# Expert choice: constant tables on GpSimd one block earlier, first selection round on the PSUM logits, the first part's weight shift on GpSimd

## The chip, the cores and the metric

One core of a Trainium2 chip runs the whole program. The metric is the device time of one execution in microseconds (us). TensorE is PE in the profile (PEld is its weight load), VectorE is DVE, ScalarE is ACT, GpSimd is POOL and SyncE is SP.

## The reference, cut to what matters

Two transformer layers over x of 4 x 1024 tokens with 256 features. The change lies in the feed-forward part of the first layer, a mixture of experts in which each expert chooses its tokens. Its input xf is the modulated layer norm of x:

```python
logits = xf @ Wr.T                       # T = 4096 tokens, E = 48 experts
vals, idx = jax.lax.top_k(logits.T, cap) # cap = 128 tokens of each expert
w = jax.nn.softmax(vals, axis=-1)
xg = xf[idx]
h = gelu(einsum('ecd,esdm->ecsm', xg, W1) + b1)   # S = 4 blocks, M = 256
y = einsum('ecsm,esmk->ecsk', h, W2) + b2
y = y.reshape(E, cap, D) * w[..., None]
out = zeros.at[idx.reshape(-1)].add(y.reshape(-1, D))
```

## The kernel before, in words

`front` (the first attention) comes first, then `expert_choice`, then `performer` and `networks` (the second layer). `expert_choice` has two blocks with a barrier of all engines between them.

**First block (lines 670 to 810).** Eight groups of 512 tokens. DVE takes the layer norm's statistics (L105 to L111), POOL the power -1/2 (`rsqrt_rows`, L116, one instruction a group, with a wait for DVE's `var_ready` ahead of it), DVE the shift (L697) and ACT and DVE the normalised rows (L727, L701). PE transposes them, ACT modulates (L736), PE transposes back, ACT copies (L754), SP stores to `h_dram` (L667). PE multiplies with the router (L789) into `lists_ps`: three parts of 16 experts, each with 8 lists of 512 logits an expert, so that a part fills 128 partitions. At the end DVE copies part 0 to SBUF (L718) and ACT parts 1 and 2 (L772); SP waits for its last stores (L669). Then the barrier.

**Second block.** A part's choice goes through these steps, all on part 0 before the first expert and on parts 1 and 2 between the experts:

- `rounds` (L1037 to L1040, DVE): 16 rounds, each with MAX8, the indices of the eight and their replacement by a lowest value; the 16th has no replacement. They give `top`, the 128 best of each list in order.
- `turn_top`, `send_lists`, `send_pairs`, `send_edge`, `rank` (PE) with `turn_back`, `sort` and `counts` between them (DVE): a merge of the 8 lists that finds the smallest kept value and each list's offset in its expert's result.
- `placed` and `move(moved)` (L1125, L1126, DVE): shifts each list's indices by its offset in seven steps of 1, 2, 4, ... 64 places. A step is two instructions: multiply by one minus a bit, then multiply the shifted list by the bit and add. `join_indices` (L1308, PE) adds the lists of an expert, `indices` (L1145, DVE) writes `index`, and POOL gathers rows of `h_dram` for the first five experts (`gather`, L916, L908, L919).
- `weights_in`, `move(moved_w)` (DVE), `join_weights` (L1312, L1313, PE), `weights` (L1150, L1151, DVE): the same for the softmax weights.

DVE's order by hand is: the tables (L1189 to L1201: `by_expert`, `same`, `picks`, `sign`), `rounds(0, 0, 16)`, the merge, `move(moved)`, `indices(0)`, `move(moved_w)`, `rounds(1, 0, 8)` (eight rounds of part 1 ahead of the loop), `weights(0)`, and then the loop over experts with `add(e)` (L1158, adds b2 to the result) and two rounds of a later part behind it. POOL's order is: `ranks_i`, `ranks`, `shifts`, `rows_i`, `before` (L941, waits for DVE's `same`), sums of weights for the second layer (L948), five gathers, and then per expert a scatter (L930) and the gather five ahead. PE's order is: the folding of the second layer's weights (L1353 to L1387), the merge of part 0, `join_indices`, `join_weights`, `turn(0)` (L1318, transposes the gathered rows), `up(0)` (L1327), `turn(1)`, and then for each expert e: `up(e + 1)` with `back(e - 1)` (L1349) after its second of four s, `turn(e + 2)`, `down(e)` (L1341). So `back(0)` stands in the middle of `up(2)` and waits for `add(0)`. SP loads an expert's weights into a ring of eight; the load for expert e + 8 waits for `add(e)`.

`Steps` (v, m) gives each instruction a semaphore; calling it also waits for that semaphore on the same engine, `mark` doesn't wait.

Of the kernel before, what the change touches and what calls it, by code (L numbers as in the profile page):

```python
# [28 lines left out]
NG = NT // G  # L29
E, S, M = 48, 4, 256  # L30
KS = D // S
CAP = int(1.5 * T / E)
# [583 lines left out]
def expert_choice(nc, mk, g, a):  # L616

    with ExitStack() as ctx:
# [7 lines left out]
        lists = t.sb("lists", [P, PHASES, GT])  # L626
        h_dram = nc.dram_tensor("h_dram", (T, D), F32, kind="Internal").ap()
# [16 lines left out]
        with ExitStack() as c3:  # L644
# [13 lines left out]
            wrT_blank = mk.sem("ec_wrT_blank")  # L658
            h_out = [mk.sem("ec_h_out0"), mk.sem("ec_h_out1")]
            with nc.Block() as block:  # L660
# [10 lines left out]
                @block.gpsimd  # L671
                def _(pool):
                    pool.memset(wrT[:], 0.0).then_inc(wrT_blank, 1)
                    for n in range(NG):
                        pool.wait_ge(var_ready, n + 1)
                        if n >= 2:
                            pool.wait_ge(shift_ready, n - 1)
                        rsqrt_rows(pool, rstd[:, n % 2], var[:, n % 2], g.minus_half, G, rstd_ready)

                @block.vector  # L680
                def _(dve):
# [36 lines left out]
                    dve.tensor_copy(lists[:, 0, :], lists_ps[:, 0, :]).then_inc(lists_out, 1)  # L718
# [96 lines left out]
        with ExitStack() as c2:  # L815
# [13 lines left out]
            top, at, at_f = t.sb("top", [P, CAP]), t.sb("at", [P, CAP], U32), t.sb("at_f", [P, CAP])  # L829
            picks, topT, order, kept = t.sb("picks", [P, 2, HALF]), t.sb("topT", [P, HALF]), t.sb("order", [HALF, 2, P]), t.sb("kept", [HALF, P])  # L830
            edge_row, edge, stat, pos = t.sb("edge_row", [EP, 2]), t.sb("edge", [P, 2]), t.sb("stat", [P, 3]), t.sb("pos", [P, 7])
            off, shifts, bits_u, bits = t.sb("off", [P, 1], U32), t.sb("shifts", [P, 7], U32), t.sb("bits_u", [P, 7], U32), t.sb("bits", [P, 2, 7])
            rows_i, sign_i, sign = t.sb("rows_i", [P, 1], I32), t.sb("sign_i", [P, 1], I32), t.sb("list_sign", [P, 1])
            ranks_i, ranks, keep, ex = t.sb("ranks_i", [P, P], I32), t.sb("ranks", [P, P]), t.sb("keep", [P, P]), t.sb("top_ex", [P, P])
            moved = t.sb("moved_list", [P, 2, P])
            moved_w = t.sb("moved_weights", [P, 2, P])
            same, before, by_expert = t.sb("same", [P, P]), t.sb("before", [P, PHASES, P]), t.sb("by_expert", [P, EP])
# [7 lines left out]
            of_pair = lambda ap, i: ap.rearrange("p (q i e) -> p i q e", i=2, e=EP)[:, i]  # L845
# [15 lines left out]
            own, same_ready, tables, befores = mk.sem("top_dve"), mk.sem("same_ready"), mk.sem("pick_tables"), mk.sem("list_befores")  # L861
            found, top_turned, topT_ready, lists_sent, edged, edge_sent = (
                mk.sem("top_found"), mk.sem("top_turned"), mk.sem("topT_ready"), mk.sem("lists_sent"), mk.sem("top_edged"), mk.sem("edge_sent"))
            picked, sorted_lists, pairs_sent = mk.sem("picked"), mk.sem("sorted_lists"), mk.sem("pairs_sent")
# [4 lines left out]
            with nc.Block(no_gpsimd_drain=True) as block:  # L869
# [34 lines left out]
                def _(pool):  # L904
# [22 lines left out]
                    def scatter(e):  # L927
# [103 lines left out]
                def _(dve):  # L1031
# [62 lines left out]
                    def placed(p):  # L1094
# [3 lines left out]
                        if p == 0:  # L1098
                            dve.wait_ge(tables, 5)
# [101 lines left out]
                    v(dve.tensor_scalar(sign[:], sign[:], -2.0, 1.0, ALU.mult, ALU.add))  # L1201
                    rounds(0, 0, CAP // TOP)
# [70 lines left out]
                def _(pe):  # L1273
                    def turn_top(p):
                        pe.wait_ge(found, p + 1)
                        pe.wait_ge(picked, 1)
# [20 lines left out]
                    def rank(p):  # L1297
                        pe.wait_ge(counted, p + 1)
                        if p == 0:
                            pe.wait_ge(tables, 5)  # L1300
                        else:
                            pe.wait_ge(befores, p)
# [93 lines left out]
                    join_weights(0)  # L1396
# [1491 lines left out]
```

## Time and profile before

| what | us |
|---|---|
| runs of the kernel before | 1605.09, 1602.79, 1597.62 (median 1602.79) |
| the profiled execution, its own time | 1605.74 |
| its span | 1604.0 |
| PE busy | 1475.6 (92%) |
| DVE busy | 1157.0 (72%) |
| ACT busy | 695.4 (43%) |
| POOL busy | 540.5 (34%) |

The span runs from the first to the last instruction of the profiled execution; 1.7 us of its time lie around it. Times in the rows below are us from the span's start. The first block of `expert_choice` lies from 100 to 145, the choice of part 0 from 145 to 214, the expert loop from there to 495. In a row of the timeline the first number is the start and the second the time to the end of the merged instructions; a bracket at the end gives the engine's idle time ahead of the row and what ended it (a name with q is that engine's sequencer).

### The profile page before, as it was taken

The numbers are of one execution on the slowest core, as the hardware profiler recorded it, in microseconds if no ns is written. First come the engines' busy times: TensorE is split into PE (matmuls) and PEld (weight loads), VectorE is DVE, ScalarE is ACT, GpSimd is POOL, SyncE is SP. The second block draws the span as 40 slices with busy tenths as digits, with TensorE's granted clock in tenths as the row PEclk, the third lists the DMA queues.
The fourth block names the chain that finished last, engine by engine and source line by source line (L and its number), as shares of the span: only waits on it lengthen the run. The fifth ranks groups of instructions, "written<-read, shape, count | busy, mean of one in ns | idle before, by whom it ended". The sixth has DMA issues, their size and how long they took to land. (4 is left out here: it accounts for less than half of the span.)

```text
span 1604.0 us, 23600 instructions
## 1 busy us (share of the span) xinstructions
PE 1475.6 (92%) x8679; PEld 1216.3 (76%) x8679; DVE 1157.0 (72%) x2287; ACT 695.4 (43%) x1297; POOL 540.5 (34%) x529
## 2 busy tenths in 40 slices
PE   8887559999994799999998999999999999989997
PEld 7444458999993566666646888888887989979996
DVE  6576795774104887888647878787886888999995
ACT  1135124555553222222223333333347767767774
POOL 2412025555652222222310220000005555557666
PEclk9889679999997999999999999999999999999999
DMA  6547829999973111111014000000203000000001
GB/s 210 205 144 243 272 59 269 272 291 275 289 192 91 53 40 40 40 40 40 27 53 132 1 27 27 27 27 27 66 14 125 14 27 14 1 1 28 27 15 40
DMA packets 121538, 151.62 MB, mean 95 GB/s; under 512 B 13344, under 2 KB 89672, under 8 KB 120400
## 3 DMA queue, kind: packets, MB, share of 16 engines
q1 hardware_dynamic: 107632, 128.63, 24.5%
q0 software_dynamic: 9216, 12.59, 4.3%
q10 hardware_dynamic: 4576, 8.90, 1.6%
q8 instruction: 69, 1.13, 0.3%
q14 instruction: 45, 0.37, 0.1%
HBM read 116.50 MB, written 33.60 MB: 94 GB/s over the span
## 5 line engine op out<-in xcount | busy, mean ns | idle before, releaser
L2555 POOL TENSOR_TENSOR ff_hid_lo<-ff_hid,ff_hid_hi 128x512 fp32r<-128x512 f32 x128 | 173.6, 1359 | 160.4 <-ACT ff_hid_hi L2470 159.0
L1327 PE MATMUL h_ps<-xT,w 128*128 128x128 f32 x1536 | 204.1, 287 | 1.1 <-ACT xT L967 1.1
L1327 PEld LDWEIGHTS h_ps<-xT,w 128*128 128x128 f32 x1536 | 191.2, 199 | 9.5 <-issue 9.5
L2807 PE MATMUL ff_down<-ff_w_hi,ff_hid_hi 128*128 128x256 f32 x512 | 146.5, 286 | 7.0 <-POOL ff_hid_lo L2555 4.5
L2808 PE MATMUL ff_down<-ff_w_lo,ff_hid_hi 128*128 128x256 f32 x512 | 144.9, 283 | 0.0
L2809 PE MATMUL ff_down<-ff_w_hi,ff_hid_lo 128*128 128x256 f32 x512 | 144.9, 283 | 0.0
L1441 PE MATMUL k_ring<-w_hi,hT_hi 128*128 128x512 f32 x256 | 118.8, 464 | 9.6 <-DVE hT_lo L1653 3.7
L1877 PE MATMUL k_acc<-wide_rows,hk 128*128 128x512 f32 x256 | 119.7, 599 | 2.5 <-ACT wide_rows L1807 2.5
L1158 DVE TENSOR_TENSOR yT<-yT_ps,b2T 128x256 f32<-128x256 f32 x48 | 20.4, 425 | 133.2 <-PE yT_ps L1341 131.0
L2253 PE MATMUL q_out_ps<-kv_sums,wide_rows 128*128 128x256 f32 x512 | 115.5, 379 | 0.0
L1441 PE MATMUL q_ring<-w_hi,hT_hi 128*128 128x512 f32 x256 | 108.8, 425 | 4.7 <-PEq L99 2.7
L1798 ACT ACTIVATE k_squares<-k_ring 128x1024 f32<-128x1024 f32 x32 | 32.8, 1024 | 181.2 <-PE k_ring L1443 181.2
L2807 PEld LDWEIGHTS ff_down<-ff_w_hi,ff_hid_hi 128*128 128x128 f32 x512 | 97.9, 191 | 14.4 <-POOL ff_hid_lo L2555 6.8
L2793 PE MATMUL ff_ring<-ff_rowsT_hi,ff_w_hi 128*128 128x512 f32 x256 | 102.9, 402 | 4.8 <-DVE ff_hid L2647 2.8
L2253 PEld LDWEIGHTS q_out_ps<-kv_sums,wide_rows 128*128 128x128 f32 x512 | 96.3, 190 | 13.2
L973 ACT ACTIVATE act_h<-h_ps,b1T 128x128 f32<-128x128 f32 x384 | 104.1, 392 | 0.6 <-PE h_ps L1327 0.6
L2794 PE MATMUL ff_ring<-ff_rowsT_lo,ff_w_hi 128*128 128x512 f32 x256 | 102.2, 399 | 0.0
L1443 PE MATMUL k_ring<-w_hi,hT_lo 128*128 128x512 f32 x256 | 102.1, 399 | 0.0
L1442 PE MATMUL k_ring<-w_lo,hT_hi 128*128 128x512 f32 x256 | 101.9, 398 | 0.0
L2795 PE MATMUL ff_ring<-ff_rowsT_hi,ff_w_lo 128*128 128x512 f32 x256 | 101.0, 395 | 0.0
L2808 PEld LDWEIGHTS ff_down<-ff_w_lo,ff_hid_hi 128*128 128x128 f32 x512 | 97.9, 191 | 4.0
L1443 PE MATMUL q_ring<-w_hi,hT_lo 128*128 128x512 f32 x256 | 100.8, 394 | 0.0
(468 smaller groups left out, 3519.9 us busy)
## 6 DMA issues: line engine op xcount, KB each, us to landing
w<-in_L_ffn_W_dram SPq DMA_DIRECT2D x48, 1024.0 KB, 5.9
w<-in_L_ffn_W_dram SPq DMA_DIRECT2D x48, 256.0 KB, 8.2
expert_sum_dram<-f_zero SPq DMA_DIRECT2D x8, 1024.0 KB, 14.9
x<-in_L_attn_x_dram SPq DMA_DIRECT2D x4, 1024.0 KB, 12.6
h_dram<-hg SPq DMA_DIRECT2D x8, 512.0 KB, 3.7
h_dram<-hk SPq DMA_DIRECT2D x8, 512.0 KB, 5.9
hq<-h_dram SPq DMA_DIRECT2D x8, 512.0 KB, 4.3
y_dram<-hq SPq DMA_DIRECT2D x8, 512.0 KB, 2.9
```

The lines of the kernel that those rows point to most:

```text
L973: last = act.activation(act_h[:, e % 2, s * KD + c, :], h_ps[:, e % 2, s * KD + c, :], ACT.Gelu, bias=b1T[:, e * S + s, c:c + 1])
L1327: last = pe.matmul(h_ps[:, e % 2, s * KD + c, :], w1[:, ring_slot(e % RING), s, k, c::KD], xT[:, e % 2, k, :], start=(k == 0), stop=(k == ...
L1441: pe.matmul(out, x[0], w[0][:, cols], start=start, stop=False)
L1443: return pe.matmul(out, x[1], w[0][:, cols], start=False, stop=stop)
L1877: last = pe.matmul(acc[:, k, cols], hk[:, n % KV_RING, j, k * P:(k + 1) * P], dash[:, n % 2, j, cols], start=(j == 0), stop=(j == G - 1))
L2253: last = pe.matmul(out_ps[:, i % 2, 0:D], qnT[:, i % 2, c, :], kv_out(i // TB)[:, c, :], start=(c == 0), stop=(c == CH - 1))
L2555: pool.tensor_tensor(hid_lo[:, m % PARTS, :], hid[:, m % WHOLES, :], hid_hi[:, m % PARTS, :].bitcast(F32), ALU.subtract).then_inc(part_low, 1)
L2793: pe.matmul(slot(u), high[:, d, cols], x[n % 2][:, d, :], start=(d == 0), stop=False)
L2794: pe.matmul(slot(u), high[:, d, cols], x_low[n % 2][:, d, :], start=False, stop=False)
L2807: pe.matmul(into, hid_hi[:, m % PARTS, tile], high[:, c, :], start=(c == 0 and j % 2 == 0), stop=False)
L2808: pe.matmul(into, hid_hi[:, m % PARTS, tile], low[:, c, :], start=False, stop=False)
L2809: last = pe.matmul(into, hid_lo[:, m % PARTS, tile], high[:, c, :], start=False, stop=(c == CF - 1 and j % 2 == 1))
```

## The change

The tables that DVE made after the barrier are made by POOL in the first block, one piece after each group's `rsqrt_rows`. DVE no longer copies part 0 of the logits: it does the first of the 16 rounds straight from PSUM, and the replacement writes the SBUF copy. The second block begins with `rounds(0, 1, 15)`. The shift of part 0's weights goes from DVE to POOL, behind the five gathers, with three instructions a step for two. PE's `join_weights(0)` goes from ahead of `turn(0)` to behind `up(1)` and `turn(2)` in the loop's first pass. The moved tiles are allocated one level further out.

```diff
@@ first block, gpsimd @@
+                    m = Steps(pool, made)
+                    def tables(n):
+                        if n == 0:
+                            m.mark(pool.memset(same[:], 0.0))
+                            m.mark(pool.memset(sign[:], 1.0))
+                            m(pool.memset(stat[:], 1.0))
+                        if n < NG - 1:
+                            lists_of = [q for q in range(LISTS) if q % (NG - 1) == n]
+                            for q in lists_of:
+                                m(pool.affine_select(out=same[:].rearrange("p (n e) -> p n e", e=EP), in_=same[:].rearrange("p (n e) -> p n e", e=EP),
+                                                     compare_op=ALU.not_equal, fill=1.0, base=-EP * q, pattern=[[0, LISTS], [-1, EP]],
+                                                     channel_multiplier=1))
+                                if q:
+                                    m(pool.affine_select(out=sign[:], in_=sign[:], compare_op=ALU.is_ge, fill=1.0 - 2.0 * (q % 2), base=EP * q - 1,
+                                                         pattern=[[0, 1]], channel_multiplier=-1))
+                        if n == NG - 1:
+                            m.mark(pool.affine_select(out=before[:, 0], in_=same[:], compare_op=ALU.is_ge, fill=0.0, base=-1,
+                                                      pattern=[[EP, LISTS], [0, EP]], channel_multiplier=-1))
+                            m(pool.tensor_copy(by_expert[:], same[:, 0:EP]))
+                        if n in (3, 4):
+                            m(pool.tensor_copy(picks[:, n - 3, :].rearrange("p (q e) -> p q e", e=EP), of_pair(g.ident[:], n - 3)))
...
                         rsqrt_rows(pool, rstd[:, n % 2], var[:, n % 2], g.minus_half, G, rstd_ready)
+                        tables(n)
@@ first block, vector @@
-                    dve.tensor_copy(lists[:, 0, :], lists_ps[:, 0, :]).then_inc(lists_out, 1)
+                    v(dve.max(top[:, 0:TOP], lists_ps[:, 0, :]))
+                    v(dve.max_index(at[:, 0:TOP], top[:, 0:TOP], lists_ps[:, 0, :]))
+                    dve.match_replace(lists[:, 0, :], top[:, 0:TOP], lists_ps[:, 0, :], LOWEST).then_inc(lists_out, 1)
@@ second block, gpsimd @@
-                    pool.wait_ge(same_ready, 1)
-                    pool.affine_select(out=before[:, 0], in_=same[:], compare_op=ALU.is_ge, fill=0.0, base=-1,
-                                       pattern=[[EP, LISTS], [0, EP]], channel_multiplier=-1).then_inc(tables, 1)
...
                     for e in range(LEAD):
                         gather(e)
+                    m = Steps(pool, pool_moved)
+                    pool.wait_ge(weights_cut, 1)
+                    for i in range(7):
+                        of, to, step = moved_w[:, i % 2, :], moved_w[:, (i + 1) % 2, :], 1 << i
+                        m.mark(pool.tensor_tensor(to, of, bits[:, 1, i:i + 1].to_broadcast([P, P]), ALU.mult))
+                        m(pool.tensor_tensor(shifted_w[:, 0:P - step], of[:, 0:P - step], bits[:, 0, i:i + 1].to_broadcast([P, P - step]), ALU.mult))
+                        m(pool.tensor_tensor(to[:, step:], to[:, step:], shifted_w[:, 0:P - step], ALU.add))
+                    pool.sem_inc(valued, 1)
@@ second block, vector @@
+                        if p == 1:
+                            v(dve.tensor_scalar(own_list[:, 0:1], rows_i[:], 4, None, ALU.logical_shift_right))
...
-                    v(dve.tensor_reduce(by_expert[:], g.ident[:].rearrange("p (n e) -> p e n", e=EP), AX.X, ALU.add))
-                    v(dve.tensor_copy(same[:].rearrange("p (n e) -> p n e", e=EP), by_expert[:].unsqueeze(1).to_broadcast([P, LISTS, EP])))
-                    dve.sem_inc(same_ready, 1)
-                    v(dve.memset(stat[:, 2:3], 1.0))
-                    for i in range(2):
-                        v(dve.tensor_copy(picks[:, i, :].rearrange("p (q e) -> p q e", e=EP), of_pair(g.ident[:], i)))
-                    dve.sem_inc(picked, 1)
-                    dve.wait_ge(tables, 4)
-                    v(dve.tensor_scalar(own_list[:, 0:1], rows_i[:], 4, None, ALU.logical_shift_right))
-                    v(dve.tensor_copy(sign_i[:], own_list[:, 0:1]))
-                    v(dve.tensor_scalar(sign_i[:], sign_i[:], 1, None, ALU.bitwise_and))
-                    v(dve.tensor_copy(sign[:], sign_i[:]))
-                    v(dve.tensor_scalar(sign[:], sign[:], -2.0, 1.0, ALU.mult, ALU.add))
-                    rounds(0, 0, CAP // TOP)
+                    rounds(0, 1, CAP // TOP - 1)
...
                     weights_in(0)
+                    dve.sem_inc(weights_cut, 1)
                     indices(0)
-                    move(moved_w, 0, 7)
-                    dve.sem_inc(valued, 1)
                     rounds(1, 0, AHEAD)
                     weights(0)
@@ second block, tensor @@
                     join_indices(0)
-                    join_weights(0)
                     turn(0)
...
                         if e + 2 < E:
                             turn(e + 2)
+                        if e == 0:
+                            join_weights(0)
```

The waits on `picked` and `same_ready`, and the fifth count of `tables`, go with them.

## Rows read from the trace of the kernel before

**Rows 1.** TensorE over the stretch 140 to 236, timeline

```profile
149.89 5.47 PE L1368 MATMUL h_ps<-features,w_turned 128*128 128x128 f32 x32 [1.97 <-ACT w_turned L998]
...
162.81 3.84 PE L1368 MATMUL h_ps<-features,w_turned 128*128 128x128 f32 x32 [1.97 <-ACT w_turned L998]
...
180.79 0.45 PE L1387 MATMUL h_ps<-ident,b_rows 48*128 48x48 f32 x2
183.97 0.69 PE L1277 MATMUL pick_ps<-top,picks 128*64 128x128 f32 x2 [2.73 <-DVEq L1043]
...
213.33 0.61 PE L1312 MATMUL pick_ps<-by_expert,moved_weights 128*128 128x16 f32 x2 [5.54 <-DVEq L1215]
...
214.20 0.67 PE L1318 MATMUL x_ps<-ident,xg 128*128 128x128 f32 x2
...
226.04 1.09 PE L1341 MATMUL yT_ps<-act_h,w 128*64 128x128 f32 x16
227.07 2.15 PE L1327 MATMUL h_ps<-xT,w 128*128 128x128 f32 x16
232.87 0.69 PE L1349 MATMUL y_ps<-ident,yT 128*128 128x128 f32 x2 [3.65 <-DVE yT L1158]
233.35 3.31 PE L1327 MATMUL h_ps<-xT,w 128*128 128x128 f32 x16
```

**Rows 2.** Stretches: length, busy us of PE, PEld, DVE, ACT, POOL; PEclk, DMA share, GB/s

```profile
152.00:154.00 2.00, 2.00 (x11) 2.00 (x11) 1.90 (x6) 0.00 (x0) 0.30 (x1) 0.50 1.00 354
...
233.00:236.00 3.00, 3.00 (x15) 3.00 (x16) 2.86 (x8) 0.47 (x1) 1.70 (x3) 0.50 0.54 162
...
240.00:480.00 240.00, 238.78 (x2277) 225.14 (x2275) 108.67 (x360) 130.41 (x434) 136.73 (x212) 1.00 0.93 265
```

**Rows 3.** VectorE from 142 to 214, timeline

```profile
142.66 0.69 DVE L718 COPY lists<-lists_ps 128x512 f32<-128x512 f32 x1 [8.24 <-PE lists_ps L789]
145.12 0.37 DVE L1189 TENSOR_REDUCE by_expert<-ident 128x16 f32<-128x128 f32 x1 [1.77 <-PEq L660]
...
147.62 0.69 DVE L1037 MAX8 top<-lists 128x8 f32<-128x512 f32 x1
...
149.93 0.70 DVE L1037 MAX8 top<-lists 128x8 f32<-128x512 f32 x1
...
207.90 0.17 DVE L1145 CAST index<-pick_ps 128x16 uint32<-128x16 f32 x1
...
213.36 0.69 DVE L1037 MAX8 top<-lists 128x8 f32<-128x512 f32 x1
```

**Rows 4.** SyncE's queue ahead of the barrier, timeline, and its waits

```profile
130.68 11.52 SPq L667 DMA_DIRECT2D h_dram<-hg  x4
...
SPq L669 <- DMA h_dram<-hg: 2.4, 1, 2.4
```

**Rows 5.** GpSimd, instructions by line and shape: busy us, mean ns | idle before

```profile
L948 POOL TENSOR_TENSOR w_part<-w_part,w 128x256 f32<-128x256 f32 x6 | 4.4, 727 | 0.5
...
L908 POOL TENSOR_TENSOR pool_spare<-minus_half 128x1 f32<-128x1 f32 x96 | 19.4, 202 | 120.1 <-ACT y L980 116.0
...
L941 POOL TENSOR_SCALAR_AFFINE_SELECT before<-same 128x128 f32<-128x128 f32 x1 | 0.3, 349 | 0.0
```

**Rows 6.** GpSimd, timeline: two of eight rsqrt, the fifth gather

```profile
128.36 1.17 POOL L116 TENSOR_TENSOR rstd<-var,minus_half 128x4 f32<-128x4 f32 x1 [3.22 <-DVE var L111]
132.76 1.01 POOL L116 TENSOR_TENSOR rstd<-var,minus_half 128x4 f32<-128x4 f32 x1 [3.22 <-DVE var L111]
...
216.03 0.99 POOL L919 DMA_INDIRECT xg<-h_dram,slot  x1
```

**Rows 7.** ScalarE, timeline: the last group's normalised rows

```profile
135.71 1.58 ACT L727 ACTIVATE z<-x,shift,rstd 128x256 f32<-128x256 f32 x3
```

**Rows 8.** The gathers of line 919, from 205 to 240

```profile
L919 POOL DMA_INDIRECT xg<-h_dram,slot x6: 986/992/1297, 209.1 to 236.8; - x6
...
DMA to landing us min/median/max: 2.8/2.8/3.6
```

More of the change, by code:

```diff
@@ L626, in expert_choice @@
         lists = t.sb("lists", [P, PHASES, GT])
+        top, at = t.sb("top", [P, CAP]), t.sb("at", [P, CAP], U32)
+        same, before, by_expert = t.sb("same", [P, P]), t.sb("before", [P, PHASES, P]), t.sb("by_expert", [P, EP])
+        picks, stat, sign = t.sb("picks", [P, 2, HALF]), t.sb("stat", [P, 3]), t.sb("list_sign", [P, 1])
+        of_pair = lambda ap, i: ap.rearrange("p (q i e) -> p i q e", i=2, e=EP)[:, i]
         h_dram = nc.dram_tensor("h_dram", (T, D), F32, kind="Internal").ap()
@@ L657, in expert_choice @@
             logits_done, lists_out, wrT_done, wrT_copied = mk.sem("ec_logits"), mk.sem("ec_lists_out"), mk.sem("ec_wrT"), mk.sem("ec_wrT_copied")
-            wrT_blank = mk.sem("ec_wrT_blank")
+            wrT_blank, made = mk.sem("ec_wrT_blank"), mk.sem("ec_tables_made")
             h_out = [mk.sem("ec_h_out0"), mk.sem("ec_h_out1")]
@@ L827, in expert_choice @@
             fold_ps = h_ps[:].rearrange("p q c n -> p (q c n)")
-            top, at, at_f = t.sb("top", [P, CAP]), t.sb("at", [P, CAP], U32), t.sb("at_f", [P, CAP])
-            picks, topT, order, kept = t.sb("picks", [P, 2, HALF]), t.sb("topT", [P, HALF]), t.sb("order", [HALF, 2, P]), t.sb("kept", [HALF, P])
-            edge_row, edge, stat, pos = t.sb("edge_row", [EP, 2]), t.sb("edge", [P, 2]), t.sb("stat", [P, 3]), t.sb("pos", [P, 7])
+            at_f = t.sb("at_f", [P, CAP])
+            topT, order, kept = t.sb("topT", [P, HALF]), t.sb("order", [HALF, 2, P]), t.sb("kept", [HALF, P])
+            edge_row, edge, pos = t.sb("edge_row", [EP, 2]), t.sb("edge", [P, 2]), t.sb("pos", [P, 7])
             off, shifts, bits_u, bits = t.sb("off", [P, 1], U32), t.sb("shifts", [P, 7], U32), t.sb("bits_u", [P, 7], U32), t.sb("bits", [P, 2, 7])
-            rows_i, sign_i, sign = t.sb("rows_i", [P, 1], I32), t.sb("sign_i", [P, 1], I32), t.sb("list_sign", [P, 1])
+            rows_i = t.sb("rows_i", [P, 1], I32)
             ranks_i, ranks, keep, ex = t.sb("ranks_i", [P, P], I32), t.sb("ranks", [P, P]), t.sb("keep", [P, P]), t.sb("top_ex", [P, P])
             moved = t.sb("moved_list", [P, 2, P])
-            moved_w = t.sb("moved_weights", [P, 2, P])
-            same, before, by_expert = t.sb("same", [P, P]), t.sb("before", [P, PHASES, P]), t.sb("by_expert", [P, EP])
+            moved_w, shifted_w = t.sb("moved_weights", [P, 2, P]), t.sb("shifted_weights", [P, P])
             own_list, own_lists = t.sb("own_list", [P, PHASES], I32), t.sb("own_lists", [P, PHASES])
@@ L844, in expert_choice @@
             ln_rows = t.sb("ln_rows", [P, 2, D])
-            of_pair = lambda ap, i: ap.rearrange("p (q i e) -> p i q e", i=2, e=EP)[:, i]
             GB_, DB_, N_, REM, OFF, ROOM, TAKEN = range(7)
@@ L860, in expert_choice @@
             elu_consts, wave_consts, consts_out = mk.sem("elu_consts"), mk.sem("wave_consts_done"), mk.sem("consts_out")
-            own, same_ready, tables, befores = mk.sem("top_dve"), mk.sem("same_ready"), mk.sem("pick_tables"), mk.sem("list_befores")
+            pool_moved, weights_cut = mk.sem("pool_moved"), mk.sem("weights_cut")
+            own, tables, befores = mk.sem("top_dve"), mk.sem("pick_tables"), mk.sem("list_befores")
             found, top_turned, topT_ready, lists_sent, edged, edge_sent = (
                 mk.sem("top_found"), mk.sem("top_turned"), mk.sem("topT_ready"), mk.sem("lists_sent"), mk.sem("top_edged"), mk.sem("edge_sent"))
-            picked, sorted_lists, pairs_sent = mk.sem("picked"), mk.sem("sorted_lists"), mk.sem("pairs_sent")
+            sorted_lists, pairs_sent = mk.sem("sorted_lists"), mk.sem("pairs_sent")
             edge_ready, top_exp, counted, ranked, shifted, gathered, indexed, valued, weighed = (
@@ L1098, in placed @@
                         if p == 0:
-                            dve.wait_ge(tables, 5)
+                            dve.wait_ge(tables, 4)
                         v.mark(dve.tensor_copy(pos[:, 0:3], pick_ps[:, 0, 4:7]))
@@ L1275, in turn_top @@
                         pe.wait_ge(found, p + 1)
-                        pe.wait_ge(picked, 1)
                         pe.matmul(pick_ps[0:HALF, 0, 0:P], picks[:, 0, :], top[:], start=True, stop=True)
@@ L1298, in rank @@
                         pe.wait_ge(counted, p + 1)
-                        if p == 0:
-                            pe.wait_ge(tables, 5)
-                        else:
+                        if p:
                             pe.wait_ge(befores, p)
```

## The prediction

> **What bounds the kernel now.** I read the timeline of TensorE first, because its waits show where the stretch around the change loses time. The folding of the second layer's weights ends at 180.79 + 0.45 = 181.24. Then PE stands 2.73 us until VectorE has found the lists, at 183.97. It stands again before `join_weights(0)` at 213.33, whose releaser is the weight shift on DVE, and `turn(0)` follows only behind it, at 214.20. The last stall is 3.65 us ahead of `back(0)` at 232.87, released by DVE's `add(0)` [rows 1]. The stretches come next: from 240 to 480 PE is busy 238.78 of 240 us at full clock, so whatever the loop's start gains passes on to the end. Behind the last stall, from 233 to 236, the granted clock is 0.50, the lower of its two levels (1.2 of 2.4 GHz) [rows 2]. The timeline of VectorE shows why `add(0)` is late: the tables from 145.12 to 147.62, rounds of 149.93 - 147.62 = 2.31 us, `index` written at 207.90 + 0.17 = 208.07, and part 1's eight rounds only from 213.36 [rows 3]. So DVE is the bound from the barrier to `add(0)`, with PE's folding close behind it.
>
> **The change part by part.** *The barrier.* SP ends its issues at 130.68 + 11.52 = 142.20 and waits 2.4 us for the last store, to 144.6 [rows 4]. The engines start at 145.12, so the release costs 0.5. DVE's copy begins at 142.66 and takes 0.69 [rows 3]; a round in its place ends at 142.66 + 2.31 = 144.97. No row shows a round that reads PSUM. The copy of the same 512 columns from PSUM takes 0.69 and MAX8 from SBUF 0.69 [rows 3], so I take it at the same price. DVE is then the last to come, and with 0.5 for the release the barrier opens at 145.5, **0.4 later**. The ends: 0, if the release was already under way, and 1.6, if all of the 1.77 us from the copy's end (143.35) to 145.12 is a cost that comes behind DVE.
>
> *DVE ahead of the lists.* It loses the tables (2.50) and one round (2.31), less 0.4: its lists are ready 4.4 us earlier. PE had only 2.73 us of waiting there, and its folding starts 0.4 later, so it takes the lists up at 181.24 + 0.4 = 181.64, **2.3 us earlier**. The other 2.1 us are lost behind the folding. The merge up to `index` is unchanged and moves by 2.3: `index` is written at 205.8.
>
> *The tables on POOL.* Eight selects for `same`, seven for `sign`, `before`, and three copies are 19 instructions that read SBUF, at most 0.35 each [rows 5], and there are three memsets. Two of the 19 stand in most groups, some 0.9 us with their waits; POOL idles 3.22 us ahead of each rsqrt [rows 6]. I cost them at nothing. A late rsqrt would show only beyond ScalarE's slack: the last rstd is there at 132.76 + 1.01 = 133.77 [rows 6], and ACT takes it up at 135.71 [rows 7], a cover of 1.9 us. In the trace the rsqrt beside DVE's updates of x takes 1.17 us, and the last, beside none, 1.01 [rows 6]. The Trainium skill (SBUF — State Buffer, "Who interferes with whom") says that a VectorE instruction with two SBUF inputs and a GpSimd instruction that reads SBUF hold each other up, the second waiting the whole length of the first. By it the tables could also stop DVE; that is the third rival below. By the rows' 0.16 a group the sum stays as it is.
>
> *DVE behind `index`.* The weight shift goes (213.36 - 208.07 = 5.29 us), and part 1's rounds run from 205.8 to 205.8 + 8 x 2.31 = 224.3. In the trace they end at 213.36 + 18.5 = 231.9 and PE is released 1.0 later, at 232.87, behind `weights(0)` and `add(0)`. DVE alone would now release `back(0)` at 225.3. The one small instruction that `list_order` gains falls into the loop, where DVE is busy 108.67 of 240 us [rows 2]: nothing.
>
> *The shift on POOL.* It waits behind five gathers, which end at 216.03 + 0.99 = 217.02 [rows 6], now 214.7. No row shows a two-input instruction of 128 columns, nor one with a broadcast column. From 202 ns at one column and 727 ns at 256 [rows 5] I work out 0.20 us plus 2.06 ns a column. Seven multiplies have 128 columns, and seven multiplies and seven adds have 127, 126, 124, 120, 112, 96 and 64: 896 + 2 x 769 = 2434 columns, 5.0 us; 21 x 0.20 = 4.2 us; two waits a step at 0.08 (0.5 us over six instructions, [rows 5]), 1.2 us. The sum is 10.4 us, so the weights are shifted at **225.1**. The ends: all 21 at 202 ns, 5.4 us (220.1), and all at 727 ns, 16.5 us (231.2). What is queued behind it on POOL is `scatter(0)`, which needs the output of `back(0)` anyway.
>
> *PE.* The first gather starts at 209.1 and lands 2.8 later [rows 8], at 211.9, now 209.6. `turn(0)` no longer stands behind `join_weights(0)`, so it comes 214.20 - 209.6 = 4.6 us earlier, and with it all up to `turn(2)`, which is done when `down(0)` starts at 226.04 [rows 1]: now 221.4. Then `join_weights(0)` waits until 225.1. **The added wait is 3.7 us**, and behind it in the queue stand `down(0)`, `up(2)` and `back(0)`, and through these DVE's `add(0)`, ACT's output of expert 0 and SP's load of expert 8. The join takes 214.20 - 213.33 = 0.9, and from `down(0)` to the middle of `up(2)` PE needs 227.07 + 2.15 - 226.04 = 3.2 [rows 1]. So `back(0)` comes at 225.1 + 0.9 + 3.2 = 229.2, and `add(0)`, ready before, no longer holds it. Against 232.87 that is **3.7 us earlier**: one stall of 3.65 goes, another of 3.7 comes ahead of it, and the net is PE's earlier start.
>
> *The clock.* Behind the stall of 3.65 the granted clock was 0.50 [rows 2], and 16 matmuls took 3.31 us where 16 at full clock took 2.15 [rows 1]; with `back(0)` some 1.5 us. An idle of 1.97 ahead of 149.89 was followed by 0.50 at 152 [rows 2] and 32 matmuls in 5.47; the same idle ahead of 162.81 by the same 32 in 3.84 [rows 1]. So a gap does not always bring the clock down. The new gap is as long as the old one, so I take the same loss and no gain; the ends are 0 and 1.5 us gained.
>
> *The sum.* 3.7 us. The profiled execution's 1605.74 (span 1604.0) would become 1602.0. That execution lies 2.95 above the median of the three runs, 1602.79, so for the median I forecast **1599.1**.
>
> **The rivals.**
> 1. *The shift is quicker and DVE decides.* If POOL needs no more than 6.7 us (0.26 an instruction), PE does not wait at `join_weights(0)`, and DVE's 225.3 together with PE's own 221.4 + 0.9 + 3.2 = 225.5 sets `back(0)`: 7.4 us earlier. With no gap the clock may stay up, another 1.5. The time is 1602.79 - 8.9 = 1593.9. For it: 202 ns at one column. Against it: 727 at 256.
> 2. *The shift is slower, and the kernel too.* The place is PE's wait at `join_weights(0)`, the price POOL's two-input instruction with a broadcast column. It decides from 10.4 + 3.7 = 14.1 us on, 0.61 an instruction. At 727 ns each, `back(0)` comes at 231.2 + 0.9 + 3.2 = 235.3, 2.4 late: 1605.2. Against it: half the columns of that row. For it: no row has such an operand.
> 3. *The tables hold DVE up in the first block.* If each of the 19 stopped DVE for 0.35, DVE would be 6.6 us late there, 4.7 beyond the cover, and the sum would be 1.0 slower: 1603.8. This is the page's rule at its hardest; against it stands that a table starts after its rsqrt, when most of DVE's updates are over, and the 0.16 us [rows 6].
> 4. *The gap falls so that the clock stays up.* 3.7 + 1.5 = 5.2: 1597.6.
>
> That the change doesn't do what it says would show in DVE's lists not coming earlier; with PE's folding as the next bound even half of the 4.4 us would give the same 2.3.
>
> **How the numbers follow.** The forecast has 0.50, rival 1 0.16, rival 2 0.12, rival 3 0.07, rival 4 0.15. The forecast's own range is 1597 to 1602 (barrier 0 to 1.6 later, a shift of 8.5 to 12). The range of 1593.5 to 1604.0 takes in rivals 1, 3 and 4 and leaves out the far part of rival 2 and runs outside; three runs of before spread from 1597.62 to 1605.09. A measurement of this kernel can tell about 0.5%, 8.0 us, from no change. Only rival 1 comes to 8.9, and from the other cases a spread of some us adds a little: 0.17 for faster by more. Slower by more needs a shift over 22 us or two mishaps: 0.03. The rest, 0.80, is within.
>
> **What would show it.** In the changed kernel's timelines: DVE's first MAX8 reads `lists_ps` near 142.7, the engines start near 145.5, PE's `turn_top` follows the folding without a wait, `index` is written near 205.8, `turn(0)` starts near 209.6, POOL's 21 instructions take some 10 us and end near 225, PE waits some 3.7 us ahead of L1312, and not ahead of `back(0)`. Wrong would be a POOL instruction of 128 columns far from 0.46 us, a wait of `turn_top` for DVE, a rsqrt of over 1.5 us, or a DVE row in the first block that is longer than before. If the loop takes another time than before from the same start, the step that passes the gain on to the end is wrong.

## The result, and the profile after

The changed kernel takes **1595.5 us**, the median of 20 runs, where the kernel before takes 1602.82 beside it on the same chip: a ratio of 0.995, with a 95% interval of 0.9939 to 0.9961. By the ratio that is a gain of 8.0 us (6.3 to 9.8; the two medians differ by 7.3), about twice the 3.7 that was forecast. The time lies within the stated range of 1593.5 to 1604.0, but outside the forecast's own, 1597 to 1602. The profiled execution took 1593.58 us, with a span of 1591.9.

TensorE's timeline of the changed kernel, from the barrier to the first output, answers to [rows 1]; a bracket holds the idle time ahead of a row and what ended it:

```profile
141.86 0.34 PE L1373 MATMUL h_ps<-ident,proj 64*128 64x64 f32 x1 [2.68 <-PEq L664]
...
159.87 3.84 PE L1388 MATMUL h_ps<-features,w_turned 128*128 128x128 f32 x32 [1.97 <-ACT w_turned L1033]
...
177.32 0.45 PE L1407 MATMUL h_ps<-ident,b_rows 48*128 48x48 f32 x2
177.70 0.69 PE L1299 MATMUL pick_ps<-top,picks 128*64 128x128 f32 x2
...
207.22 6.74 PE L1347 MATMUL h_ps<-xT,w 128*128 128x128 f32 x32 [0.56 <-ACT xT L1002]
...
214.75 4.01 PE L1347 MATMUL h_ps<-xT,w 128*128 128x128 f32 x32 [0.57 <-ACT xT L1002]
218.59 0.39 PE L1338 MATMUL x_ps<-ident,xg 128*128 128x128 f32 x2
219.72 0.39 PE L1332 MATMUL pick_ps<-by_expert,moved_weights 128*128 128x16 f32 x2 [0.74 <-POOLq L987]
220.27 1.09 PE L1361 MATMUL yT_ps<-act_h,w 128*64 128x128 f32 x16
...
223.28 0.38 PE L1369 MATMUL y_ps<-ident,yT 128*128 128x128 f32 x2
223.50 2.05 PE L1347 MATMUL h_ps<-xT,w 128*128 128x128 f32 x16
```

Three things are to be seen. `turn_top` (177.70) follows the folding with no wait, where before it waited 2.73 for VectorE. The wait ahead of `join_weights(0)` is 0.74, behind POOL. And `back(0)` at 223.28 has no stall; the 16 matmuls behind it take 2.05, where before they took 3.31 at the low clock.

For every kernel below I cut the stretch from the barrier (PE's first row behind it) into three: **A** to `turn_top`, **B** from there to `back(0)`, **C** from there to the end of the 16 matmuls behind `back(0)`. Each is a difference of starts or ends in PE's timeline. Before: 183.97 - 145.12 = 38.85, 232.87 - 183.97 = 48.90, and 233.35 + 3.31 - 232.87 = 3.79, together 91.54 (145.12 is also where the engines start in [rows 3]). After: 177.70 - 141.86 = 35.84, 223.28 - 177.70 = 45.58, and 223.50 + 2.05 - 223.28 = 2.27, together 83.69. The stretch is **7.85 us shorter**: 3.0 from A, 3.3 from B, 1.5 from C. The spans differ by 12.1. Of the other 4.3, 3.3 lie ahead of the barrier and 1.0 behind the loop, and I don't count them as the change's: in the profiles of this study the first block starts between 95.0 and 101.1 us, and from there to its last logits it takes 40.5 to 45.7 with the tables on POOL and 41.6 to 43.2 without.

VectorE's timeline, answering to [rows 3]:

```profile
139.24 0.70 DVE L747 MAX8 top<-lists_ps 128x8 f32<-128x512 f32 x1 [7.26 <-PE lists_ps L820]
...
140.85 0.68 DVE L749 MATCH_REPLACE8 lists<-top,lists_ps 128x512 f32<-128x512 f32 x1
141.85 0.69 DVE L1072 MAX8 top<-lists 128x8 f32<-128x512 f32 x1 [0.32 <-PEq L664]
...
143.46 0.68 DVE L1075 MATCH_REPLACE8 lists<-top,lists 128x512 f32<-128x512 f32 x1
...
201.69 0.17 DVE L1182 CAST index<-pick_ps 128x16 uint32<-128x16 f32 x1
202.01 0.69 DVE L1072 MAX8 top<-lists 128x8 f32<-128x512 f32 x1
...
220.54 0.26 DVE L1187 RECIPROCAL inv_total<-pick_ps 128x16 f32<-128x16 f32 x1
```

The round from PSUM takes 140.85 + 0.68 - 139.24 = 2.29, and the next one, from SBUF, 143.46 + 0.68 - 141.85 = 2.29; the engines start 0.32 behind the first. Part 1's rounds follow `index` at once and end by 220.54, ahead of `back(0)`.

GpSimd's timeline, answering to [rows 5, 6], first beside DVE's first block and then from the fifth gather:

```profile
104.95 0.54 POOL L688 TENSOR_SCALAR_AFFINE_SELECT same<-same 128x128 f32<-128x128 f32 x1
...
108.24 1.12 POOL L116 TENSOR_TENSOR rstd<-var,minus_half 128x4 f32<-128x4 f32 x1 [2.27 <-issue]
...
209.63 0.99 POOL L949 DMA_INDIRECT xg<-h_dram,slot  x1
210.64 0.41 POOL L984 TENSOR_TENSOR moved_weights<-moved_weights,bits 128x128 f32<-128x128 f32 x1
211.00 0.40 POOL L985 TENSOR_TENSOR shifted_weights<-moved_weights,bits 128x127 f32<-128x127 f32 x1
...
219.30 0.32 POOL L986 TENSOR_TENSOR moved_weights<-moved_weights,shifted_weights 128x64 f32<-128x64 f32 x1
```

The 21 instructions run from 210.64 to 219.62, **9.0 us**; a multiply of 128 columns takes 0.40 where 0.46 was estimated. Busy times by stretch, with the columns of [rows 2]:

```profile
207.00:214.00 7.00, 6.78 (x34) 6.80 (x34) 6.69 (x16) 0.08 (x1) 6.20 (x15) 0.55 0.19 59
...
219.70:224.00 4.30, 4.28 (x43) 4.08 (x44) 3.67 (x11) 2.07 (x8) 0.00 (x0) 1.00 0.16 45
228.00:468.00 240.00, 238.69 (x2278) 225.04 (x2276) 109.27 (x362) 129.84 (x432) 137.33 (x212) 1.00 0.92 266
```

The granted clock is 0.55 while `up(0)` runs and 1.00, the 2.4 GHz level, behind the join. In the loop PE is busy 238.69 of 240 us, as before. From the end of C to the end of PE's last row of `back` it takes 257.06 us after and 257.09 before: the gain at its start is passed on.

### The profile page after: what moved, and what is told of

It reads as the page before. It is cut to its first block and busy times, and to the rows that moved or that the text cites. A ratio compares the mean times of both kernels' runs of the same rounds, so it can differ in the third digit from the quotient of the medians.

```text
span 1591.9 us, 23629 instructions
## 1 busy us (share of the span) xinstructions
PE 1469.7 (92%) x8679; PEld 1210.4 (76%) x8679; DVE 1151.7 (72%) x2263; ACT 695.5 (44%) x1297; POOL 553.4 (35%) x571
## 5 line engine op out<-in xcount | busy, mean ns | idle before, releaser
L2576 POOL TENSOR_TENSOR ff_hid_lo<-ff_hid,ff_hid_hi 128x512 fp32r<-128x512 f32 x128 | 170.2, 1332 | 161.2 <-ACT ff_hid_hi L2491 159.8
## 6 DMA issues: line engine op xcount, KB each, us to landing
x<-in_L_attn_x_dram SPq DMA_DIRECT2D x4, 1024.0 KB, 12.5
```

The source lines that it names most:

```text
L2576: pool.tensor_tensor(hid_lo[:, m % PARTS, :], hid[:, m % WHOLES, :], hid_hi[:, m % PARTS, :].bitcast(F32), ALU.subtract).then_inc(part_low, 1)
```

## The experiments

A table first; its lines are worked out as A, B and C above, from one profiled execution each, and the ratio is of the times of 6 to 20 runs to the kernel before on the same chip. "At join" and "at back" are PE's waits ahead of `join_weights(0)` (in its late place) and of `back(0)`; 0 or a dash stands for none, and before, e1 and e12 join early. The edits are cut to the lines that matter. They are made to the changed kernel, those of e2 and e11 to the kernel before.

| kernel | A | B | C | sum | at join | at back | ratio (95%) |
|---|---|---|---|---|---|---|---|
| before | 38.85 | 48.90 | 3.79 | 91.54 | - | 3.65 | 1 |
| after | 35.84 | 45.58 | 2.27 | 83.69 | 0.74 | - | 0.995 (0.9939-0.9961) |
| e1 tables only | 35.84 | 48.89 | 3.81 | 88.54 | - | 3.43 | 0.9992 (0.9973-1.0011) |
| e2 shift only | 38.80 | 47.15 | 2.27 | 88.22 | 2.17 | - | 0.9955 (0.9941-0.997) |
| e3 shift on DVE | 38.85 | 48.90 | 4.11 | 91.86 | 0 | 5.36 | 0.9979 (0.9963-0.9994) |
| e4 join early | 35.70 | 58.11 | 2.27 | 96.08 | early | - | 1.0034 (1.002-1.0048) |
| e5 round behind | 40.23 | 45.61 | 2.27 | 88.11 | 1.41 | - | 0.9952 (0.9936-0.9969) |
| e6 shift twice | 37.22 | 56.60 | 2.26 | 96.08 | 10.15 | - | 1.0015 (1.0002-1.0028) |
| e7 fold split | 36.81 | 45.61 | 2.27 | 84.69 | 1.05 | - | 0.995 (0.9934-0.9965) |
| e8 and shift ahead | 40.56 | 43.83 | 2.33 | 86.72 | 0 | 0.44 | 0.9945 (0.9923-0.9966) |
| e9 fold in gaps | 34.03 | 43.86 | 2.27 | 80.16 | 0 | - | 0.992 (0.9896-0.9943) |
| e10 after again | 34.55 | 47.12 | 2.27 | 83.94 | 2.11 | - | 0.9943 (0.992-0.9967) |
| e11 e2 again | 42.42 | 45.58 | 2.27 | 90.27 | 1.27 | - | 0.9954 (0.9936-0.9971) |
| e12 e1 and e9's fold | 34.03 | 48.89 | 2.99 | 85.91 | - | 2.98 | 0.9959 (0.9941-0.9977) |

**e1: the tables and the first round alone.** The shift goes back to DVE and the join ahead of `turn(0)`:

```diff
-  (POOL) the 21 shift instructions, sem_inc(valued, 1)
   indices(0)
+  move(moved_w, 0, 7); dve.sem_inc(valued, 1)
   join_indices(0)
+  join_weights(0)
   turn(0)
```

> The tables on GpSimd and the first round ahead of the barrier, as in the changed kernel; the weight shift stays on VectorE ahead of part 1's rounds and join_weights(0) ahead of turn(0), as before. Measured by the stretch from the barrier's opening to back(0): 87.75 us before, 81.42 in the changed kernel. Theory (PE's folding caps VectorE's lead at some 3.0 us, and VectorE's rounds still release add(0)): turn_top 3.0 earlier without a wait, index 3.0 earlier, the stall ahead of back(0) still some 3.7 us with the clock at 0.50 behind it, so 84.8 and a kernel 2.9 us faster than before. Rival (VectorE's whole lead of 4.8 us counts): 83.0 and 4.7 faster. Rival (the tables cost the first block what they give): no faster than before.

```profile
228.01 0.44 PE L1362 MATMUL y_ps<-ident,yT 128*128 128x128 f32 x2 [3.43 <-DVE yT L1187]
```

A is 3.0 shorter in this profile; B and C are as before, with PE's stall ahead of `back(0)`. The times show a gain of 1.3 us, with an interval from a loss of 1.8 to a gain of 4.3, so they don't show one. What limits it is taken up in e5, e7, e11 and e12.

**e2 and e11: the shift and the late join alone**, the same kernel twice:

```diff
+  (POOL, behind five gathers) the 21 shift instructions, sem_inc(valued, 1)
   indices(0)
-  move(moved_w, 0, 7); dve.sem_inc(valued, 1)
   join_indices(0)
-  join_weights(0)
...
       turn(e + 2)
+      if e == 0: join_weights(0)
```

> The weight shift on GpSimd behind five gathers and join_weights(0) behind turn(2), as in the changed kernel; tables and all 16 rounds on VectorE behind the barrier, as before. Theory (the two halves add up: index as before, GpSimd's shift some 9.0 us, PE waits for it by some 1 us and not ahead of back(0), the clock stays up): the stretch from the barrier to back(0) is 84.4 us, and with 1.5 of the clock behind it the kernel is 4.8 us faster than before. Rival (the gain comes from the tables and the round, the shift only moves a stall from one place to another, as I forecast): a wait of over 3 us ahead of the join, the clock at 0.50 behind it, 86.5 and 1.3 faster.

> The kernel of e2 once more: its time (7.2 us faster than before, 4.8 to 9.5) and its profile (a stretch to the middle of the loop's first pass only 3.3 us shorter) don't agree. Theory (the shift alone is worth 3 to 5 us, the first profile stands, and e2's runs were lucky): 3 to 5 faster than before. Rival (the shift's half is worth the whole gain, since the folding takes the tables' half away in most executions): 6 to 8 faster than before and a stretch from turn_top to back(0) near 45.6 with a shorter wait at the join than 2.2.

PE's timeline, first e2:

```profile
183.33 0.69 PE L1285 MATMUL pick_ps<-top,picks 128*64 128x128 f32 x2 [2.90 <-DVEq L1052]
...
225.36 0.40 PE L1320 MATMUL pick_ps<-by_expert,moved_weights 128*128 128x16 f32 x2 [2.17 <-POOLq L961]
...
225.91 1.96 PE L1349 MATMUL yT_ps<-act_h,w 128*64 128x128 f32 x16
```

Then e11, the same program in another execution:

```profile
171.44 6.26 PE L1384 MATMUL h_ps<-ff_ln_col,w 128*128 128x1 f32 x32 [1.97 <-ACT w L1009]
...
185.70 0.69 PE L1285 MATMUL pick_ps<-top,picks 128*64 128x128 f32 x2
...
227.72 0.40 PE L1320 MATMUL pick_ps<-by_expert,moved_weights 128*128 128x16 f32 x2 [1.27 <-POOLq L961]
...
228.27 1.09 PE L1349 MATMUL yT_ps<-act_h,w 128*64 128x128 f32 x16
```

In e2 `turn_top` waits 2.90 for DVE; in e11 the folding ran at the low clock for longer, ended 42.49 behind the barrier, and the wait is gone. Behind the join, a gap of 2.17 was followed by a `down(0)` of 1.96, a gap of 1.27 by one of 1.09. So B and C together fall from 52.69 to 49.42 or to 47.85: 3.3 us, or 4.8 where the clock stays up. The times show more: 7.2 us (4.8 to 9.5) and 7.4 (4.7 to 10.3). The lower ends just touch 4.8; by the middle values 2.5 to 4 us are left open. e11 came out as its rival had it (6 to 8 us, B near 45.6, a shorter wait). By their times the shift and the late join alone (0.9955 and 0.9954) can't be told from the whole change (0.995): in the changed kernel the tables' half is seen in profiles and not in the times.

**e3 and e4: one half of the shift's move each.** e3 leaves the shift on DVE and joins late; e4 has it on POOL and joins early.

```diff
(e3)
-  (POOL) the 21 shift instructions, sem_inc(valued, 1)
   indices(0)
+  move(moved_w, 0, 7); dve.sem_inc(valued, 1)
(e4)
   join_indices(0)
+  join_weights(0)
   turn(0)
...
-      if e == 0: join_weights(0)
```

> The changed kernel with the shift of part 0's weights back on VectorE, between index and part 1's rounds; join_weights(0) stays behind turn(2). It tells the new place of the join from the new engine of the shift. Theory (add(0) is late because eight rounds stand behind the shift on VectorE): turn(0) as early as in the changed kernel, PE doesn't wait at the join, rounds end 5.2 us later, a stall of some 3.8 us ahead of back(0) (stretch 85.2) and the clock falls behind it: 5.3 us slower than the changed kernel, some 2 faster than before. Rival (the join's new place makes the gain): within 1 us of the changed kernel.

> The changed kernel with join_weights(0) back ahead of turn(0); the shift stays on GpSimd. Theory (PE runs its queue in order, so turn(0), up(0), up(1) wait for a shift that GpSimd ends only 17.8 us behind index): turn(0) starts at the shift's end, 14 us later than in the changed kernel; up(1), turn(2) and down(0) follow; back(0) some 12 us later than in the changed kernel (stretch 93.5), so some 5 us slower than the kernel before. Rival (PE's work up to back(0) is covered by VectorE's eight rounds, which end at the same time): within 2 us of the changed kernel.

PE's timeline of e3:

```profile
168.44 6.93 PE L1389 MATMUL h_ps<-ff_ln_col,w 128*128 128x1 f32 x32 [1.97 <-ACT w L1027]
...
232.26 0.69 PE L1362 MATMUL y_ps<-ident,yT 128*128 128x128 f32 x2 [5.36 <-DVE yT L1187]
```

And of e4:

```profile
221.35 0.61 PE L1332 MATMUL pick_ps<-by_expert,moved_weights 128*128 128x16 f32 x2 [18.18 <-POOLq L987]
...
222.22 0.67 PE L1338 MATMUL x_ps<-ident,xg 128*128 128x128 f32 x2
```

In e3 PE comes to `back(0)` earlier and waits the longer, 5.36 for 3.65: B is 48.90, as before, since DVE still ends when it did. In e4 `turn(0)` stands behind the shift, B is 12.5 longer than after, and the kernel is slower than before by 5.5 us (3.2 to 7.7). In the stretch neither half gives anything without the other. e3's time is 3.4 us (1.0 to 5.9) better than before. It has the tables' half, for which its profile leaves no room, as its folding ended 38.93 behind the barrier; that the tables give the 3.4 is not shown.

**e5: the first round behind the barrier again.**

```diff
-  max, max_index and match_replace on lists_ps
+  dve.tensor_copy(lists[:, 0, :], lists_ps[:, 0, :])
...
-  rounds(0, 1, CAP // TOP - 1)
+  rounds(0, 0, CAP // TOP)
```

> The changed kernel with VectorE's copy of part 0 ahead of the barrier again and all 16 rounds behind it; the tables stay on GpSimd in the first block. Theory (PE's folding covers VectorE: in the changed kernel the lists are ready 1.8 us before PE comes): the lists come 2.3 us later, turn_top waits some 0.5 us for them, the barrier opens 0.2 earlier, and the kernel is 0.3 us slower than the changed one, not to be told from it by its time. Rival (the first round's 2.3 us are worth their length): 2.3 us slower than the changed kernel.

```profile
158.14 6.67 PE L1386 MATMUL h_ps<-features,w_turned 128*128 128x128 f32 x32 [1.97 <-ACT w_turned L1031]
...
181.10 0.69 PE L1297 MATMUL pick_ps<-top,picks 128*64 128x128 f32 x2
```

In PE's timeline `turn_top` does not wait for DVE even so, where 0.5 us were expected. The 32 fold matmuls took 6.67, where after they took 3.84, and the folding ended 40.30 behind the barrier: later than in any of before or after. The time, 0.9952, is that of the changed kernel. The round ahead of the barrier is covered by the folding here.

**e6: the shift's work twice**, once on tiles that are no longer read, so the price is doubled and nothing else:

```diff
+  for i in range(7): the same three instructions on moved
   for i in range(7): the three instructions on moved_w
```

> The changed kernel with the 21 instructions of GpSimd's shift done twice, the first time on the index lists, which nothing reads any more. Theory (PE's wait at join_weights(0) is the price of the shift from some 8.2 us on, one for one): the shift ends 9.0 us later, PE waits 9.7 us at the join, down(0), up(2), back(0) move by 9.0 and the clock falls for some 1.5 more: 9 to 10.5 us slower than the changed kernel, 2 to 3 slower than before. Rival (VectorE's rounds or the gathered rows set back(0)): less than 3 us slower than the changed kernel.

```profile
226.75 0.61 PE L1337 MATMUL pick_ps<-by_expert,moved_weights 128*128 128x16 f32 x2 [10.15 <-POOLq L992]
```

The join waits 10.15 instead of 0.74, for 9.1 more on POOL. B grows by 11.0: 9.4 of it is the wait, and the join, `down(0)` and half of `up(2)` take 1.9 longer behind it, at the low clock, less 0.3 of a quicker `up(0)`. The kernel is slower than before by 2.4 us (0.3 to 4.5). So the shift stands one for one on the path behind `turn(2)`, and rival 2 of the prediction is real: it only needed a dearer shift.

**e7, e8, e9 and e12: the folding out of the way.** e7 puts `turn_top(0)` ahead of the last eight fold matmuls. e8 also puts the shift behind three gathers in place of five. e9 has e8's shift, and does `turn_top(0)` ahead of all 32 of the fold's last matmuls, which then fill PE's waits in the merge. e12 is e1 with e9's order of folding.

```diff
(e9)
   the 32 small matmuls of ff_ln_col
+  turn_top(0); send_lists(0)
   the sum w_part<-ones
-  the 32 matmuls of ff_shift_col, the two transposes of b2
-  turn_top(0); send_lists(0)
+  8 of ff_shift_col; send_pairs; 12; send_pairs; edge, rank; 12, transposes
...
(POOL)
-  for e in range(5): gather(e)
+  for e in range(3): gather(e)
   the 21 shift instructions
+  for e in range(3, 5): gather(e)
```

> The changed kernel with PE's last folding split: 24 of the 32 small matmuls of the wave network ahead of turn_top(0) and send_lists(0), the other 8 and the two transposes of b2 behind them, where PE waits for VectorE's sort. Theory (PE's folding caps the lead): turn_top starts when VectorE has found the lists, 34.1 us behind the barrier's opening for 35.8, and back(0) and the kernel come 1.7 us earlier than in the changed kernel. Rival (the split folding holds up send_pairs, or another step is the bound): no faster than the changed kernel.

> As e7, with GpSimd's weight shift behind three gathers and ahead of the other two. Theory (PE's wait of 0.7 us at the join goes; VectorE's eighth round then releases add(0), 0.3 to 0.6 us earlier at back(0)): 2.0 to 2.4 us faster than the changed kernel. Rival (the fourth gathered tile comes too late for turn(3), or the weights are not ahead of the rounds): as e7 or slower.

> The changed kernel with the shift behind three gathers (as e8) and with PE's last foldings taken out of the way of the choice: turn_top(0) and send_lists(0) directly behind the first small matmuls, and the sum of w2, the wave network's 32 small matmuls and b2's transposes in three pieces, in PE's waits for VectorE's two sorts and index shift. Theory (the profiles so far have PE's folding end 35.7 to 40.6 us behind the barrier by the clock it is granted, and whatever lies above VectorE's 34.1 is lost): turn_top at 34.1 to 35.3, and with e8's 43.8 us from there back(0) at 78 to 79; 3 us faster than the changed kernel at its best and 4 to 5 in the median, 12 faster than before. Rival (the folding's clock is one execution's accident, or the pieces hold up the sorts): as e8, 7 to 9 faster than before.

> The kernel of e1 (tables and first round moved, shift and join as before) with PE's foldings in the gaps as in e9. Theory (in e1 the folding's clock takes the lead away: 1.3 us measured, 2.9 in its profile): turn_top at 34.1 to 35.3, the stretch to back(0) near 83.5, and 3 to 5 us faster than before. Rival (the tables' half is worth nothing, whatever PE does): within 1.5 us of before.

PE's timeline of e9:

```profile
180.23 0.69 PE L1301 MATMUL pick_ps<-top,picks 128*64 128x128 f32 x2 [6.17 <-DVEq L1080]
...
183.72 1.71 PE L1408 MATMUL h_ps<-ff_shift_col,w 128*128 128x4 f32 x8
...
187.22 2.72 PE L1408 MATMUL h_ps<-ff_shift_col,w 128*128 128x4 f32 x12
...
196.02 2.70 PE L1408 MATMUL h_ps<-ff_shift_col,w 128*128 128x4 f32 x12
...
220.63 0.29 PE L1334 MATMUL pick_ps<-by_expert,moved_weights 128*128 128x16 f32 x2
...
224.09 0.38 PE L1371 MATMUL y_ps<-ident,yT 128*128 128x128 f32 x2
```

Now `turn_top` waits 6.17 for DVE, which shows where DVE's own lists stand: A is 34.03 with the tables and a round taken from it, against 38.85: 4.8 less, as the working had it (2.50 + 2.31). The 32 matmuls lie in waits that PE has anyway. e7 gained nothing over the changed kernel, where 1.7 us were expected: what it keeps of the folding ahead of `turn_top`, at the low clock, still ended behind the lists. e8, from which 2.0 to 2.4 were expected, can't be told from the changed kernel by its time, and its stretch is 3.0 longer, since its folding ran at the low clock too (A 40.56). It has no wait at the join, and B is 43.83 for e7's 45.61: 1.05 of it is e7's wait, 1.06 is `up(0)`, which took 5.36 for 6.42 by the clock of that execution, and 0.44 is lost again ahead of `back(0)`, behind DVE. With both, **e9 takes 1593.59 us and has the lowest time here**, 0.992 of before, 12.8 us less (9.1 to 16.7); beside it the changed kernel again (e10) had 1595.73, and their intervals overlap, so its lead on the changed kernel is shown in the stretch (3.5 us) and not surely in the time.

e12 bears on what hid the tables' half in e1. PE's timeline of e12:

```profile
179.19 0.69 PE L1292 MATMUL pick_ps<-top,picks 128*64 128x128 f32 x2 [6.24 <-DVEq L1070]
...
228.08 0.44 PE L1362 MATMUL y_ps<-ident,yT 128*128 128x128 f32 x2 [2.98 <-DVE yT L1187]
```

With the shift on DVE as in e1, and only the folding moved, the time falls by 6.6 us (3.7 to 9.5) where e1's fell by 1.3 (a loss of 1.8 to 4.3). The stretch falls by 5.6; 0.9 of that comes back behind it, where the clock stays low (the next `down` takes 1.79 for 1.09), so 4.7 are left. In the profile the cause is plain: DVE sets A, at 34.03 for the 38.85 that it sets before, and the folding no longer does (35.84 in e1). The folding's move was not run without the tables, so how much of the 6.6 it would give by itself in an execution with a slow folding is not shown.

**e10: the changed kernel again**, without an edit, for a second profile.

> The changed kernel itself once more, on the chip of the other three, for a second profile and a ratio that can be set beside theirs. Theory (the gain is 6.3 us behind turn_top and up to 3.0 ahead of it, by the folding's clock): from turn_top to back(0) 45.6 us again, wherever turn_top lies between 35.7 and 40.6; 6 to 8 us faster than before. Rival (the first profile's stretch was an accident): from turn_top to back(0) over 47.

```profile
179.73 0.69 PE L1299 MATMUL pick_ps<-top,picks 128*64 128x128 f32 x2
...
221.73 0.40 PE L1332 MATMUL pick_ps<-by_expert,moved_weights 128*128 128x16 f32 x2 [2.11 <-POOLq L987]
...
222.28 1.89 PE L1361 MATMUL yT_ps<-act_h,w 128*64 128x128 f32 x16
224.10 2.92 PE L1347 MATMUL h_ps<-xT,w 128*128 128x128 f32 x16
226.85 0.38 PE L1369 MATMUL y_ps<-ident,yT 128*128 128x128 f32 x2
```

The busy times by stretch put the granted clock behind the join at 0.57:

```profile
222.00:225.00 3.00, 3.00 (x24) 2.64 (x24) 1.68 (x5) 0.11 (x1) 0.00 (x0) 0.57 0.00 0
```

In this execution the folding was faster (A 34.55), and `up(0)` took 5.29 where the first took 6.74, so PE reached the join 1.4 sooner against the shift, waited 2.11, and the clock fell: B is 47.12, as the rival had it, and not 45.6 again. What `up(0)` gives is lost at the join, since the shift ends the wait there, and the clock costs 1.5 more. The sum is 83.94, near the 83.69 of the first, but by other terms: the folding gave what the clock took.

## Why the prediction was right and wrong, step by step

*The barrier*: right within its bounds. The round from PSUM costs what it does from SBUF, and the last logits to the barrier take 0.16 more than before, for 0.4 forecast. That DVE's round is what the barrier waits for is not shown: in e5, with the tables on POOL and only the copy on DVE, the same stretch is 140.87 - 138.29 = 2.58, where it is 2.62 after and 2.46 before.

*DVE ahead of the lists, with PE's folding as the cap*: the order of the two is as forecast in the profile of the changed kernel. The failing part is **that the folding's end was a fixed time**, 36.1 behind the barrier, read off one execution. It was 35.9 and 34.6 in the two profiles of the changed kernel; over all kernels whose folding order is unchanged it lies between 34.6 and 42.5, by the clock granted to the same matmuls. So the tables' half is worth nothing in one execution (e11's A without it is set by the folding alone) and about 4 in another, and a single sum of 2.3 hid that spread. e12's profile shows that the cap is real.

*The tables on POOL*: right, nothing on the path. The last power -1/2 begins 32.45 behind DVE's first row of the block, for 32.41 before. DVE's rows of the changed kernel in the first block, by line and shape:

```profile
L716 DVE SCALAR_TENSOR_TENSOR x<-gated,tok,x 128x256 f32<-128x256 f32 x24 | 10.0, 479 | 0.0
...
L726 DVE SCALAR_TENSOR_TENSOR shift<-mv,rstd 128x4 f32<-128x4 f32 x8 | 1.4, 176 | 2.5 <-POOL rstd L116 2.3
```

```profile
131.26 0.27 DVE L726 SCALAR_TENSOR_TENSOR shift<-mv,rstd 128x4 f32<-128x4 f32 x1 [1.19 <-POOL rstd L116]
```

The two-input update of x takes 479 ns (before 480). Of the eight small shifts seven take 0.16, as before, and the last, which runs beside a select on POOL, 0.27; that is the mean's 176 for 162, and the sign of a longer DVE row that the prediction named, at 0.11 us against a cover of 1.9. It is the select that grew: 0.54 beside DVE's update of x, against 0.34 for the quickest of the eight. So rival 3 did not come. The Trainium skill (SBUF — State Buffer, "Who interferes with whom") says that a VectorE instruction with two SBUF inputs and a GpSimd instruction that reads SBUF get in each other's way. The trace agrees, and by these rows GpSimd bears most of it: the select is 0.2 us longer, and DVE loses 0.11 once.

*The shift on POOL*: the mechanism right, **the term mis-sized**: 9.0 us for 10.4, in e10 as well. The line through 202 and 727 ns gave 0.46 at 128 columns; it took 0.40.

*PE's wait at the join*: 0.74 in the first profile and 2.11 in e10, not 3.7. In the first the weights came 219.62 - 141.86 = 77.76 behind the barrier, for 225.1 - 145.5 = 79.6 forecast, 1.8 earlier (0.3 by `index`, 1.5 by the shift); and `turn(2)` was done at 218.98 - 141.86 = 77.1, for 75.9, since `up(0)` ran mostly at the low clock (6.74, where `up(1)` took 4.01). 3.7 - 1.8 - 1.2 is 0.7.

*The clock*: **wrong in the first profile, right in the second.** I took the new gap to be followed by the low clock like the old one. In the first profile it was 0.74 long, the clock stayed at 1.00, and C is 2.27 for 3.79. This is rival 4 (chance 0.15) as to the clock; it came by a shift that was quicker than costed, but not as quick as the 6.7 us of rival 1, and without DVE deciding. In e10 the gap was 2.11 and the clock fell: from `down(0)` to `back(0)` PE took 226.85 - 222.28 = 4.57 for the 3.2 of the sum, which gives back nearly all that C gained.

The ledger of the first profile: 3.7 forecast, plus 0.24 (barrier), plus 1.84 (weights sooner), 0.25 (join 0.65 for 0.9), 0.19 (`down(0)` and half of `up(2)` in 3.0 for 3.2), plus 1.52 (clock) is 7.74; measured, 7.85 - 0.16 = 7.69. In e10 the weights and the join are 3.40 sooner (1.6 of it by `index`, behind the quicker folding), and the clock is worth 1.52 - 1.37 = 0.15: 3.7 + 0.24 + 3.40 + 0.15 = 7.49, for 7.60 - 0.16 = 7.44. So **the failing steps are the shift's price**, with which the weights were forecast 1.5 too late in both profiles, the folding's fixed end, which e10's folding undercut by 1.6, and the clock behind the gap, 1.5 in the first. That both come to nearly the same sum is chance.

*The loop passes the gain on*: right, 257.06 and 257.09.

The chances put 0.80 on a change within 0.5%; the ratio of 0.995 lies at that edge. The stated range held because it takes in rivals 1, 3 and 4, of which none came whole. What stays open: the shift's half (e2, e11) measures 2.5 to 4 us more in time than its stretch shows, and so how the 8.0 us of the whole change divide between its halves. One profiled execution against some ten timed ones can't tell whether the clock does this in other executions.

## What to carry to other kernels

An engine's lead is worth only what the next engine's stage lets through; where that stage runs at a clock that differs from execution to execution, cost the lead at both clocks, not at the one that the profile happened to catch. Work whose place is free (here the folding's last matmuls) belongs in the waits behind a chain of small steps, not ahead of it: that took the cap off (e12, e9). Here a producer moved to another engine paid only with its consumer moved behind work that does not need it (e3, e4).

## What was not expected of the hardware

The same 32 small matmuls of `ff_ln_col` took 3.92 us in one execution of the changed kernel (e10: 167.82 to 171.74) and 4.03 in another, and 6.93 in e3 (granted clock 0.94, 0.93 and 0.51); the 32 fold matmuls took 3.84 after and 6.67 in e5, each behind the same idle of 1.97. Gaps ahead of the join of 0.74, 1.05, 1.27 and 1.41 were followed by full clock in this study, gaps of 2.11, 2.17 and 10.15 by the low one (`down(0)` 1.89, 1.96 and 1.98 where it is 1.09 at full clock). A round over 512 columns costs DVE the same from PSUM and from SBUF: 2.29 us from its first row to the end of its last.
